# Five graph layers on one core: the adjacency kept in a ring by destination, spans of 12 nodes, one-hots for 8 tiles at a time

### Which function is being tuned?

```python
edge_index = jnp.stack([src, dst])
h = relu(layernorm(x)); x = x + L0(h)   # sum over 8 types: segment_sum(h[src] * w, by type and dst) @ W[type]
h = relu(layernorm(x)); x = x + L1(h)   # h + alpha * ((segment_sum(h[src] * w, dst) / deg) @ W.T + b)
h = relu(layernorm(x)); x = x + L2(h)   # twice: mean by (dst, type10) @ W[type10], plus h @ root + bias; relu between
                                        # type10 = argmax(edge_attr[:, 16:26])
h = relu(layernorm(x)); x = x + L3(h)   # normalise((segment_sum(h[src], dst) / cnt) @ W_rel.T + b + h @ W_root.T)
```

### What does the change do?

Destination spans are 12 instead of 14. The adjacency goes to a buffer of 4 x 128 + 12 destinations, a ring by destination: ACT copies all columns of a group's product but the first, DVE adds the first column (`dve_join`) in place of PE's carry product, and SP writes one block of 128 destinations after 16 groups; DVE folds the end of the ring into its start and clears. One-hots are built for four groups (8 tiles) at a time with broadcast operands, in pass 0 as a product of a relation one-hot and a weighted destination one-hot. The constant row (`iota_ps`) is a part of `iota` in SBUF. Edges are counted per relation in pass 2 rather than pass 0, relation types are formed block by block in pass 0, and ACT copies and clears the ring over nodes in all gather passes.

```diff
-WIN = 14
+WIN = 12
-TAKEN_BY_ACT = [3]
+TAKEN_BY_ACT = [0, 2, 3]
-COUNTS = [0]
+COUNTS = [0, 2]
+        iota_ps = iota[:, 0:R2 * WIN]
+        eqr_ps = sb("eqr", [P, tiles4, R0])[:, :, :]
...
-        def sp_flush_ring(sp, k, r, parity):
+        def sp_flush_block(sp, k, b):
...
-            sp.dma_start(adj[ai][:, :, bass.ds(base, CAP)],
-                         abufs[ai][:, :, parity, :]).then_inc(flushed, 16)
+            sp.wait_ge(folded, b + (ai * NB + 1))
+            sp.dma_start(adj[ai][:, :, bass.ds(b * P, P)],
+                         abufs[ai][:, :, bass.ds(ring_place(b), P)]).then_inc(flushed, 16)
...
+            sp.wait_ge(flushed, 16 * NB)
+            sp.wait_ge(cleared, NB + 1)
+            sp_load_chunk(sp, 1, 0, True, range(EARLY_PIECES if EARLY_CHUNK else 0, PIECES))
...
-                        pool.wait_ge(flushed, 16 * ITER)
-                        pool.memset(abuf_w[:, 0:NB * CAP], 0.0).then_inc(pool_prep, 1)
+                        pool.wait_ge(piece_used, NC * PIECES)
+                        pool.memset(abufs[1], 0.0).then_inc(pool_prep, 1)
+                        pool.memset(ring[:, R0 + 1:, :], 0.0).then_inc(pool_prep, 1)
...
-            act.activation(abufs[ai][:, :, parity, bass.ds(place, WIN)],
-                           bank[2 + u % BANKS][:, 0:NB * WIN].rearrange("p (b n) -> p b n", n=WIN),
+            act.activation(abufs[ai][:, :, bass.ds(place + 1, WIN - 1)],
+                           bank[2 + u % BANKS][:, 0:NB * WIN].rearrange("p (b n) -> p b n", n=WIN)[:, :, 1:],
                            ACT.Copy).then_inc(placed, 1)
...
+                        if b is not None and first_turn + u == 4:
+                            act.wait_ge(folded, b + (BUILDS[k] * NB + 1))
+                            act.wait_ge(cleared, b + (BUILDS[k] * NB + 1))
...
+            pe.wait_ge(joined, g + (ai * NG + 1))
-            if carry is not None:
-                before = parity if u % RING else 1 - parity
-                pe.wait_ge(placed, g + (ai * NG + BANKS))
-                last = pe.matmul(pa.rearrange("p (b n) -> p b n", n=WIN)[:, :, 0:1],
-                                 ident_h[:, :] if ai else ident[:, :],
-                                 abufs[ai][:, :, before, bass.ds(carry, 1)], start=False, stop=True)
...
+        def dve_onehots(dve, k, g, h, batch):
+            gi, n = GATHER[k], RELS[k] * WIN
+            tiles = bass.ds(GT * g, tiles4)
+            o = oh[:, h * tiles4:(h + 1) * tiles4, 0:n]
+            dve.wait_ge(seg_done, g + (gi * NG + BATCH_GROUPS))
+            if k == 0:
+                if not isinstance(batch, int) or batch:
+                    dve.wait_ge(oh_ready, batch)
+                dve.tensor_tensor(eqd[:, h, :, :], iota_ps[:, 0:WIN].unsqueeze(1).broadcast_to([P, tiles4, WIN]),
+                                  local[:, tiles].unsqueeze(2).broadcast_to([P, tiles4, WIN]),
+                                  ALU.is_equal).then_inc(oh_part, 1)
+                dve.tensor_tensor(eqr_ps, iota_ps[:, 0:R0].unsqueeze(1).broadcast_to([P, tiles4, R0]),
+                                  key[:, tiles].unsqueeze(2).broadcast_to([P, tiles4, R0]),
+                                  ALU.is_equal).then_inc(oh_part, 1)
+                dve.wait_ge(oh_part, 3 * batch + 1)
+                dve.tensor_tensor(eqdw, eqd[:, h, :, :], weight[:, tiles].unsqueeze(2).broadcast_to([P, tiles4, WIN]),
+                                  ALU.mult).then_inc(oh_part, 1)
+                dve.wait_ge(oh_part, 3 * batch + 3)
+                dve.tensor_tensor(o.rearrange("p t (r d) -> p t r d", d=WIN),
+                                  eqr_ps.unsqueeze(3).broadcast_to([P, tiles4, R0, WIN]),
+                                  eqdw.unsqueeze(2).broadcast_to([P, tiles4, R0, WIN]),
+                                  ALU.mult).then_inc(oh_ready, 1)
+                return
...
+            dve.tensor_tensor(o, iota_ps[:, 0:n].unsqueeze(1).broadcast_to([P, tiles4, n]),
+                              key[:, tiles].unsqueeze(2).broadcast_to([P, tiles4, n]),
+                              ALU.is_equal).then_inc(oh_ready, 1)
...
+        def dve_join(dve, k, g, u, place):
+            ai = BUILDS[k]
+            dve.wait_ge(placed, g + (ai * NG + BANKS + 1))
+            dve.wait_ge(joined, g + (ai * NG + BANKS))
+            one = abufs[ai][:, :, bass.ds(place, 1)]
+            dve.tensor_tensor(one, one, bank[2 + u % BANKS][:, 0:NB * WIN].rearrange(
+                "p (b n) -> p b n", n=WIN)[:, :, 0:1], ALU.add).then_inc(joined, 1)
...
+        def dve_fold_adjacency(dve, k, b):
+            ai, q = BUILDS[k], b + k * NB
+            groups = min(BODY * b + HEAD + 4, NG) if isinstance(b, int) else BODY * b + (HEAD + 4)
+            head = abufs[ai][:, :, bass.ds(ring_place(b), WIN)]
+            tail = abufs[ai][:, :, RB:RB + WIN]
+            dve.wait_ge(placed, groups + (ai * NG + BANKS))
+            dve.wait_ge(joined, groups + (ai * NG + BANKS))
+            step_on(dve, q, dve.scalar_tensor_tensor(head, tail, first_slot[:, bass.ds(b, 1)], head,
+                                                     ALU.mult, ALU.add))
+            dve.tensor_scalar(tail, tail, other_slot[:, bass.ds(b, 1)], None, ALU.mult).then_inc(folded, 1)
...
-            dve_relations(dve)
             dve.wait_ge(flag_ok, 1)
```

More of the change, by code:

```diff
@@ L29 @@
 BANKS = 2
-HALF = 4
 PAIR = 2
@@ L51 @@
 AT_ONCE = 4
-PE_LOADS = {0: 4, 2: 8}
+BATCH_GROUPS = 4
 PASSES = 5
-FIN = 16
-TAKEN_BY_ACT = [3]
+FIN = 24
+TAKEN_BY_ACT = [0, 2, 3]
 EXTRA = 8
+EARLY_PIECES = 2
+TYPED = 34
 RELS = [R0, 1, R2, R2, 1]
@@ L79, in graph_layers @@
     NFC = NC - 1
-    ND = N + CAP
-    EARLY_CHUNK = STEP * RING * 2 * (NB - 2 - PIECES) - LATE >= CHUNK
+    ND = NB * P
+    RB = SLOTS * P
+    EARLY_CHUNK = STEP * RING * 2 * (NB - 2 - EARLY_PIECES) - LATE >= CHUNK
     BATCH = 5
@@ L86, in graph_layers @@
     assert NG == HEAD + BODY * (NB - 2) and STEP * BODY == P
-    assert NB % PIECE == 0 and PAD_DST - N >= NB * WIN
+    assert NB % PIECE == 0 and PAD_DST - N >= NB * WIN and TYPED * (NB - 2) <= NT < TYPED * (NB - 1)
     def rows(b):
@@ L172, in carve @@
             return a if dt == F32 else a.bitcast(dt)
[L175 to L178, removed]
+        ring = carve((R2 + 1) * RW).rearrange("p (r n) -> p r n", n=RW)
+        col[0] = (R0 + 1) * RW
+        few_logits = carve(TYPED * R2).rearrange("p (t r) -> p t r", r=R2)
+        few_eq = carve(TYPED * R2 // 2).bitcast(BF16).rearrange("p (t r) -> p t r", r=R2)
+        few_top = carve(TYPED)
+        col[0] = (R2 + 1) * RW
+        piece_at = col[0]
+        carve(EARLY_PIECES * PIECE_COLS)
+        abuf_w = carve(NB * (RB + WIN))
+        abufs = [abuf_w.rearrange("p (b n) -> p b n", n=RB + WIN),
+                 abuf_w.bitcast(BF16)[:, 0:NB * (RB + WIN)].rearrange("p (b n) -> p b n", n=RB + WIN)]
         neglo = carve(NT + EXTRA)
@@ L210, in graph_layers @@
         low_i = carve(NT, I32)
+        assert col[0] <= piece_at + EARLY_PIECES * PIECE_COLS
+        col[0] = col_prep
+        base_i = carve(NG + 1, I32)
         base_f = carve(NG + 1)
@@ L253, in graph_layers @@
         oh_ready = sem("oh_ready")
+        oh_part = sem("oh_part")
         seg_done = sem("seg_done")
@@ L262, in graph_layers @@
         placed = sem("placed")
+        joined = sem("joined")
+        folded = sem("folded")
+        cleared = sem("cleared")
         flushed = sem("flushed")
+        few_loaded = sem("few_loaded")
         taken = sem("taken")
@@ L358, in sp_general @@
         def sp_general(sp):
+            sp.wait_ge(mixed, 1)
+            sp.dma_start(logits, logit_in).then_inc(logits_loaded, 16)
             for k in range(1, PASSES):
@@ L387, in sp_gather_pass @@
         def sp_gather_pass(sp, k):
-            for r in range(HEAD // RING):
-                sp_flush_ring(sp, k, r, r % 2)
             def body(j):
-                sp_flush_ring(sp, k, 2 * j + 3, 1)
+                sp_flush_block(sp, k, j)
+                if k == 0:
+                    sp_load_logits(sp, j, TYPED)
                 if k == 2:
                     sp_store_block(sp, k, j)
-                sp_flush_ring(sp, k, 2 * j + 4, 0)
-            early = PIECES if k == 0 and EARLY_CHUNK else 0
+            early = EARLY_PIECES if k == 0 and EARLY_CHUNK else 0
             with sp.Fori(0, NB - 2 - early) as j:
@@ L400, in sp_gather_pass @@
             for j in range(NB - 2 - early, NB - 2):
+                body(j)
                 sp_load_chunk(sp, 1, 0, True, [j - (NB - 2 - early)])
-                body(j)
-            if k == 2:
-                for b in range(NB - 2, NB):
+            for b in range(NB - 2, NB):
+                sp_flush_block(sp, k, b)
+                if k == 0 and b == NB - 2:
+                    sp_load_logits(sp, b, NT - TYPED * (NB - 2))
+                if k == 2:
                     sp_store_block(sp, k, b)
@@ L661, in act_copy_transposed @@
             act.wait_ge(prod_done, b + (k * NB + (k != 4)))
```

(106 more changed lines are left out.)

149 lines of the change are left out of this document (63 added, 86 removed).

### What does the profiler show before the change?

One profiled execution on the slowest core, in us unless ns is written; L12 is line 12 of the kernel. 1 busy time (PEld: TensorE's weight loads), 2 busy tenths in 40 slices (PEclk: granted clock), 3 DMA queues, 4 the chain that ended last, 5 costly groups with the idle time before them and its releaser, 6 DMA issues.

```text
span 3777.8 us, 70561 instructions
## 1 busy us (share of the span) xinstructions
PE 2548.1 (67%) x11640; PEld 1819.4 (48%) x11641; DVE 1971.6 (52%) x7062; ACT 1480.0 (39%) x4192; POOL 2295.0 (61%) x2379
## 2 busy tenths in 40 slices
PE   1888888888888975555555555554666665665678
PEld 0666666666666444444343344443444444444444
DVE  7666666666666244554444455544344444444433
ACT  2555555555555135455455554553011111111111
POOL 4676666667664027666566665653777777777720
PEclk9999999999999977776676766676556656666579
DMA  3788888888899849777678877776222222222234
GB/s 111 93 103 95 100 97 97 98 96 103 112 126 120 282 118 78 70 67 66 65 69 70 70 69 69 68 64 77 69 53 52 53 52 52 52 53 52 53 92 122
DMA packets 456799, 322.07 MB, mean 85 GB/s; under 512 B 362294, under 2 KB 398400, under 8 KB 456512
## 3 DMA queue, kind: packets, MB, share of 16 engines
q1 hardware_dynamic: 381376, 166.34, 37.8%
q0 software_dynamic: 75264, 154.29, 24.1%
HBM read 223.75 MB, written 96.72 MB: 85 GB/s over the span
## 4 chain that ended last, share of the span: by engine, by line
DMA 26%; PE 25%; issue 21%; POOL 15%; DVE 6%; ACT 2%; DVEq 2%; ACTq 2%; POOLq 0%; SPq 0%; PEldq 0%
DMA work<-node_table,stage 26%; POOL work L496 15%; PE bank L856 7%; PE bank L877 7%; PE bank L984 6%; PE bank L912 3%; DVE agg L1249 1%; DVEq L615 1%; ACTq L615 1%; ACT agg L626 1%; DVE agg L575 1%; PE bank L908 1%; PE bank L883 1%; ACT stage L647 0%; DVE work L1169 0%
## 5 line engine op out<-in xcount | busy, mean ns | idle before, releaser
L496 POOL DMA_INDIRECT work<-node_table,stage x2352 | 2282.0, 970 | 1294.1 <-issue 813.8
L856 PE MATMUL bank<-work 128*128 128x140 f32 (+1 forms) x4704 | 1213.3, 386 | 1006.5 <-DMA work<-node_table,stage 408.5
L856 PEld LDWEIGHTS bank<-work 128*128 128x128 f32 x4704 | 882.9, 253 | 1237.5 <-issue 564.9
L877 PE MATMUL bank<-agg 128*128 128x350 f32 (+1 forms) x2352 | 849.0, 475 | 0.0
L639 ACT ACTIVATE agg<-bank 128x350 f32 x784 | 371.3, 474 | 820.1 <-PE bank L883 810.0
L1196 DVE TENSOR_TENSOR agg<-agg,bank 128x140 f32 (+1 forms) x1176 | 340.9, 290 | 617.1 <-PE bank L856 488.4
L1169 DVE TENSOR_SCALAR work<-iota,key 128x140 f32<-128x140 f32 x1580 | 403.7, 297 | 391.0 <-issue 263.7
L626 ACT ACTIVATE agg<-iota,agg 128x128 f32<-128x128 f32 x1580 | 540.8, 391 | 161.4 <-issue 124.2
L877 PEld LDWEIGHTS bank<-agg 128*128 128x128 f32 (+1 forms) x2352 | 379.7, 175 | 124.8 <-issue 11.9
L631 ACT ACTIVATE agg<-agg,cols 128x256 f32<-128x256 f32 (+1 forms) x790 | 401.2, 508 | 29.6
L647 ACT ACTIVATE stage<-src 128x4 int32 (+1 forms) x588 | 115.9, 197 | 742.3 <-PE bank L856 742.3
(11 more groups left out here) (147 smaller groups left out, 1309.8 us busy)
## 6 DMA issues: line engine op xcount, KB each, us to landing
adjacency_weights<-agg SPq DMA_DIRECT2D x49, 1200.0 KB
agg<-adjacency_weights SPq DMA_DIRECT2D x30, 1280.0 KB, 6.8
work<-node_table,stage POOLq DMA_INDIRECT x2352
adjacency_counts<-agg SPq DMA_DIRECT2D x49, 600.0 KB
agg<-adjacency_counts SPq DMA_DIRECT2D x30, 640.0 KB, 4.2
agg<-in_logits SPq DMA_DIRECT2D x1, 3920.0 KB, 15.1
node_table<-work SPq DMA_DIRECT2D x48, 64.0 KB
out<-x SPq DMA_DIRECT2D x24, 64.0 KB
```

Of the source, the lines that this page charges most:

```text
L496: return pool.indirect_dma_start(dst, None, table, bass.IndirectOffsetOnAxis(ap=index, axis=0))
L856: last = pe.matmul(ps[:, 0:n], msg[:, s, :], oh[:, s % (OHRING * GT), 0:n], start=(j == 0), stop=(j == GT - 1))
L877: last = pe.matmul(pa, lo_ohs[ai][:, s, :], a_ohs[ai][:, s, :], start=(j == 0), stop=(j == GT - 1 and carry is None))
```

### How fast was the old version?

| | us |
|---|---|
| median of 3 runs | 3642.67 (3627.54 to 3647.12) |
| span of the profiled execution (no other time of it is recorded) | 3777.8 |
| POOL busy / PE / DVE / ACT in the span | 2295.0 / 2548.1 / 1971.6 / 1480.0 |
| POOL busy, PE busy, granted clock, DMA share, 700 to 1100 us (pass 0) | 272.5, 344.5, 0.96, 0.88 |
| the same, 2000 to 2400 us (pass 2) | 247.2, 219.0, 0.69, 0.77 |
| the same, 2700 to 3100 us (pass 3) | 302.5, 248.4, 0.61, 0.21 |
| the four operations at the head that form the relation types | 8.3, 8.3, 4.2, 8.3 |

### Did it help?

The edit cost 2.7% of the run time.

The changed kernel took 3732.28 us (median of 4, 3727.99 to 3737.08), the kernel before 3635.11 us beside it: 1.0272 times, 95% interval 1.0233 to 1.0312. It is slower by 97 us; 3400 us were forecast.

The account below looks back on a forecast made before the run. It took POOL's row gathers to bound the kernel, slowed by the flush in passes 0 and 2. Gains of 95, 145 and 29 us less about 20 gave 249 profiled, about 240 unprofiled: 3643 to 3400 us, range 3290 to 3530.

Parts of the forecast that it names:

- the price of the join: DVE in the building passes 0 and 2: the join of 25 columns that DVE gets was called small.
- its strongest rival: Passes 0 and 2: DVE and ACT wait for each other, 1.56 us or more per gather, about 3700 us; chance 0.08 slower.
- the batches of one-hots: One-hot building: batches replace per-tile one-hots, listed among the savings with no size of their own.
- The flush was relieved as forecast: SP's queue, passes 0 and 2: one flush per block of 16 groups rather than two, halving the packets.
- the 155 and 243 us: Passes 0 and 2: time lost to something other than POOL, put down mostly to the adjacency flush.
- POOL's pace: Gather passes: pace of POOL's row gathers, 1.25 us each in pass 3, 977 us for 784 gathers.
- Scaling the gain by the ratio of the two times: Whole kernel: 249 us of the profiled span taken as about 240 us of the unprofiled time.
- the three fifths of the loss: Passes 0 and 2: three fifths of their loss expected back, 95 and 145 us.
- the flush was the main loss: Passes 0 and 2: most loss put down to the flush; a gather behind one takes 17.84 us to land.
- 20 us between pass 0 and pass 2: Cost of about 20 us for a late first chunk and a longer clearing before pass 2.
- the 29 us of relation types at the head: Head: four operations over all edges leave it, one of 8.3 us, 29 us together.
- 240 were forecast: Whole kernel: gain of about 240 us in the unprofiled time, from 3643 to about 3400 us.

### Why was the prediction wrong?

**The step that failed is the price of the join: its work was called small and its waits were put at nothing. They are the main cause of the slowdown.** The join is the addition of each group's first column on DVE. Its work is about 0.23 us, 784 times, 180 us of DVE's own time in all, and most of that found room in DVE's idle time. With the additions and their waits left out the changed kernel took 3536.6 us in place of 3723 to 3732; with the additions done on other data and nothing waiting, 3575.8 us in place of 3722.8 on the same chip. So 147 us are waits, and about 39 us, between two chips, are work. PE's adjacency product, ACT's copy of it, DVE's join, and PE's next product into the same of two banks form a circle. DVE puts register loads and a whole batch of one-hots into it as well, and in pass 0 PE stood idle for DVE 94 us of 400. Pass 0 therefore took 1155 us, though the small flushes were gone; without the join it took 1047, at the same granted clock (0.90 and 0.91).

**The forecast had this as its strongest rival**: DVE waiting in order for ACT and ACT for DVE, with both passes at 1.56 us a gather or more, pass 0 longer by 88 us and about 3700 us, at a chance of 0.08. The time came near that, and pass 0 is 88 us longer than in a second, shorter trace of the kernel before (1067 us), but the passes ran at 1.47 and 1.40 us a gather; that the time fits is in part luck. The rival should have had far more weight: the profile before showed POOL's waits of these passes to end with ACT's staging, and the change put DVE into the circle in front of it. Its wording was only partly right as well: with the join moved behind the one-hots of its turn, DVE's wait before it fell from 140 to 35 us in 400, PE's wait for it rose from 32 to 84, and the time did not fall (3740 us).

**A term was missing: the batches slow the gathers.** The forecast named the batches of one-hots only as a relief. A gather took 1012 ns in pass 3 with them, 946 before; of 157 gathers of that pass that ran beside a batched comparison, 75 took over 1000 ns, and together these 157 took 46.6 us more than 945 ns each. With the constant row that they are compared with in PSUM, PE's output memory, instead of SBUF (and a small operand of pass 0 too), a gather of pass 3 took 944 ns, and the kernel 3678.8 us, 44 to 54 us less. The Trainium skill, "SBUF — State Buffer", section "Who interferes with whom", says that a VectorE instruction with two SBUF inputs contends with a GpSimd instruction that reads SBUF; the fall from 1012 to 944 ns agrees.

**The flush was relieved as forecast, and that paid less than forecast.** The share of the DMA engines that SP's queue took fell from 60.4% to 14.3% in pass 0 and from 43.9% to 8.0% in pass 2, and the median time for a gather to land fell from 7.5 and 6.2 us to 2.5 in both. But the 155 and 243 us that passes 0 and 2 seemed to lose against POOL's pace were read from an execution of 3777.8 us, while the timed ones lay at 3625 to 3647. In a second trace of the same kernel, of 3543 us, they lost 88 and 97 us (1067 and 1076 against 979). Scaling the gain by the ratio of the two times was wrong, since between these two executions the extra time lay wholly in the passes in question; and no row stood behind the three fifths of the loss that were to come back. Without the join and with the row in PSUM, passes 0 and 2 came to 1033 and 999 us on the chip of the second trace. So pass 2 gained 77 us, while of the 33 us of pass 0 all but about 8 come from the head. That the flush was the main loss is thus not borne out in pass 0, and in pass 2 no run parts it from the rest of the change.

**Smaller terms were right**: 20 us between pass 0 and pass 2 were forecast and 20 came, and the 29 us of relation types at the head show in the 17th gather, which starts 29 us earlier. In sum, the join and the slower gathers cost 3732.3 - 3460.7 = 272 us (on two chips; the changed kernel's own medians there are 10 us apart), and all the rest of the change gave 3545.7 - 3460.7 = 85 us, measured on one chip, where 240 were forecast. Whether the changed kernel is the slower one depends on the chip: the kernel before took 3546 to 3788 us on four, the changed kernel 3723 and 3732 us on two, 97 us more than before on one and 65 less on the other.

### What carries over to other kernels?

When a product is moved from one engine to another, draw the circle of waits that it joins, bank by bank, and price it by the waits at each turn and not by the operation's own time; here an operation of 0.2 us was done 784 times on an engine that was busy 50% of the span; without waits it cost about 39 us, and the waits around it 147. Before a gain is read from a trace, compare the trace's span with the timed runs: where they differ by 4%, as here, the extra time may lie just where the gain is sought; and where chips differ, time both kernels on the same one. For an engine that feeds gathers from GpSimd, look at the mean of one gather beside each kind of VectorE operation.

### What did the runs show of the hardware?

- A gather on POOL that runs beside a VectorE operation on two SBUF operands can take 1.54 us instead of 0.94, and those of pass 3 took 1012 ns in the mean; with one of these operands in PSUM the VectorE operation takes the same time (1157 and 1162 ns) and the gathers take 944 ns in the mean.
- The kernel with 384- and 192-byte flushes took 3546 to 3788 us in four comparisons, from chip to chip; with 512- and 256-byte flushes, in half as many packets, it took 3723 and 3732 us in two of them.
- Beside the 384- and 192-byte flushes a gather took 7.5 and 6.2 us in the median to land (5.5 and 4.0 in a second, shorter execution); beside the 512- and 256-byte ones 2.5 us, as in pass 3, which has none. The packets' medians hardly differ (25 and 15 ns before, 27 and 16 after); their means do (66 and 54 ns before, 29 and 17 after).
